# Keys and queries projected token-major, their sums of squares taken by ScalarE as running sums

## The chip, the cores and the metric

The kernel runs on one core of one Trainium2 chip, in one launch. The metric is the device time of the program in microseconds (us), the median of several executions. The core's engines are TensorE (PE in the profile; PEld are its weight loads), VectorE (DVE), ScalarE (ACT) and GpSimd (POOL); SyncE (SP) only issues DMAs here. Only TensorE, VectorE and ScalarE touch PSUM, which has 8 banks of 128 x 512 fp32.

## The reference

x has 32 sequences of 32 tokens with 512 channels (1024 tokens). A conditioning encoder and a state-space mixer give an updated x, a paged attention with a small feed-forward part gives the second update. What the change touches is the projection part of the attention:

```python
q = jnp.einsum('bsd,ed->bse', x, Wq).reshape(bsz, seqlen, HQ, D)
k = jnp.einsum('bsd,ed->bse', x, Wk).reshape(bsz, seqlen, HK, D)
v = jnp.einsum('bsd,ed->bse', x, Wv).reshape(bsz, seqlen, HK, D)
q = _rmsnorm(q, q_norm_w)        # t * rsqrt(mean(t*t) + EPS) * w, over the D = 128 channels of a head
k = _rmsnorm(k, k_norm_w)
pos = cache_seqlens[:, None] + jnp.arange(seqlen)[None, :]
q = _rope(q, pos)                # [t1*cos - t2*sin, t2*cos + t1*sin], the halves of D
k = _rope(k, pos)
```

There are HQ = 32 query heads and HK = 8 key and value heads of D = 128. Keys and values join 16 cached pages of 32 tokens for each sequence; softmax of q k / sqrt(D), times v, and an output projection follow.

## The kernel before, in words

The stages follow one another: head and encoder (to 110 us), mixer (to 236), 16 key tiles (to 335), 16 value tiles (to 380), 64 query tiles in four turns of 16 (to 598), attention (to 1132), output and feed-forward part (to 1362). There is no planner: each engine's program is written out by hand, and semaphores join them.

*Projections.* A tile is a 128 x 512 result in one of PSUM banks 0 to 3. x and the weights are split into a high and a low fp16 part, so `project` (L1627) makes 12 matmuls for it: 4 chunks of channels times high-high, high-low, low-high. For keys and queries the weights are the stationary operand and half of the tokens moves: the result is head-major, its 128 partitions the channels of one head, its 512 columns tokens. For values x is stationary and the result token-major. 512 columns of weights serve 8 tiles; `split_weights` cuts the next ones into two parts, the high on ScalarE (L737), the low on VectorE (L1128), at tiles 1 and 9 of each 16.

*Keys.* ScalarE squares the tile (L850), TensorE sums the squares over the partitions in four one-column matmuls (L1646, `key_squares`), ScalarE takes the root (L815), VectorE the reciprocal (L1269) and builds a diagonal matrix of it (L1272), TensorE spreads that over the partitions (L1654), and VectorE multiplies the rotated key by it (L1278). The rotation is three VectorE multiplications (L1262 to L1264) into two tiles of `ab`, which GpSimd adds (L600). ScalarE writes the high fp16 part (L820), VectorE the low one (L1283). Beside each tile the value cache is cut in two parts: ScalarE L837 with the DMAs L827 and L832, GpSimd L595.

*Queries.* The same, but the norm is left to the softmax: the squares (L897) are summed in 4 one-column matmuls per tile (L1697, `query_squares`) into bank 7. Rotation, GpSimd's addition (L617), high part (L886) and low part (L1312) follow, with no scaling. In turns 1 and 2 a pair of key cache pages goes along with each tile: DMA (L877), ScalarE's high part (L906), GpSimd's low part (L621). The issue of a page DMA waits, through s_kl, for an earlier page's low part.

*Head.* ScalarE applies the sines of the rotary tables (L708) and, once pkb (identity and an index row) has landed, makes tapw (L716) for the mixer, all ahead of the encoder's gelu (L726). The tables hold channel on the partitions, token on the columns.

## Time and profile before

| | us |
|---|---|
| runs, median of 3 | 1366.93 (1366.33 to 1367.98) |
| profiled execution, device time | 1364.12 |
| its span | 1362.3 |
| PE, DVE, ACT, POOL busy | 1237.0, 958.5, 721.7, 704.1 |
| mean granted clock of TensorE | 0.959 |

Groups of instructions are named by their line of the kernel before (L1632). A row of a group gives its busy time, the mean of one in ns, and the idle time ahead of it with what ended it. TensorE's matmuls overlap, so their starts or the chain tell what one costs, not its duration. Busy shares over the whole span mix stages with different limits; they are read by stage below.

### The profile page before, as it was taken

The page shows a single profiled execution, that of the slowest core. Times are in us where ns is not written, and L with a number is a line of the kernel's source. Part 1 is how long each engine was busy: PE and PEld are TensorE (multiplying, and loading weights), DVE is VectorE, ACT ScalarE, POOL GpSimd, SP SyncE. Part 2 cuts the span into 40 slices and gives each one's busy share as a digit, 9 for nine tenths or more (in the row PEclk, how much of TensorE's full clock was granted, in tenths as well). Part 3 has the DMA queues.
Part 4 walks back from the last instruction along what each step waited for, and adds up shares of the span by engine and source line. Part 5 has one row for each costly group of instructions (what it writes and reads, how often), then busy time and mean ns, then how long its engine had stood idle before and what let it go on. Part 6 is the DMA issues. An engine that isn't in the chain of part 4 may idle for free.

```text
span 1362.3 us, 33496 instructions
## 1 busy us (share of the span) xinstructions
PE 1237.0 (91%) x9846; PEld 817.8 (60%) x9846; DVE 958.5 (70%) x1835; ACT 721.7 (53%) x1371; POOL 704.1 (52%) x1105
## 2 busy tenths in 40 slices
PE   0678887887999999989999999999999998999995
PEld 0444654443456566657888888888888885444442
DVE  7546574997478999987888788788888874423235
ACT  1224553332444555337777777777777775322223
POOL 4612002553265988767777777777777760000020
PEclk9968998987999999989999999999999999999987
DMA  6200001424955665358778777777777778864001
GB/s 150 100 0 0 1 0 32 153 78 145 310 169 165 185 209 168 87 136 211 217 204 211 209 213 203 211 212 211 211 209 210 204 204 258 240 179 126 1 0 62
DMA packets 152924, 207.55 MB, mean 152 GB/s; under 512 B 16545, under 2 KB 106913, under 8 KB 152610
## 3 DMA queue, kind: packets, MB, share of 16 engines
q1 hardware_dynamic: 133746, 180.86, 47.6%
q10 hardware_dynamic: 19120, 25.96, 6.1%
q8 instruction: 31, 0.51, 0.2%
q14 instruction: 27, 0.22, 0.1%
HBM read 154.33 MB, written 52.43 MB: 152 GB/s over the span
## 4 chain that ended last, share of the span: by engine, by line
PE 79%; DVE 8%; issue 5%; ACT 2%; SPq 2%; POOL 1%; DMA 1%; POOLq 1%; ACTq 0%; DVEq 0%
PE psum L1632 14%; PE psum L1769 12%; PE psum L1819 12%; PE psum L1740 12%; PE psum L1754 8%; PE psum L1697 2%; PE psum L1772 2%; PE psum L1490 2%; PE psum L1752 1%; PE psum L1535 1%; PE psum L1622 1%; DVE ab L1263 1%; DVE ab L1264 1%; PE psum L1742 1%; PE psum L1509 1%
## 5 line engine op out<-in xcount | busy, mean ns | idle before, releaser
L1352 DVE CUSTOM_DVE_ANT_0 prob<-psum,mask,nrow 128x544 f32<-128x544 f32 x256 | 199.5, 780 | 88.5 <-PE psum L1742 86.4
L647 POOL TENSOR_SCALAR prob<-prob,ri 128x544 f32<-128x544 f32 x256 | 184.7, 722 | 105.1 <-DVE ri L1359 95.9
L1632 PE MATMUL psum<-x,w 128*128 128x512 f16 x960 | 226.2, 387 | 1.4 <-DVE vo L1303 1.4
L1740 PE MATMUL psum<-kring,q 128*128 128x512 f16 x768 | 222.5, 380 | 3.1 <-POOL kring L612 1.2
L947 ACT ACTIVATE phi<-psum 128x512 f16<-128x512 f32 (+1 forms) x256 | 166.5, 651 | 103.2 <-PE psum L1754 103.0
L1769 PE MATMUL psum<-phi,vring 128*128 128x128 f16 x2048 | 206.7, 219 | 2.3 <-DVE plo L1365 1.7
L1365 DVE TENSOR_TENSOR plo<-psum,phi 128x512 f16<-128x512 f32 (+1 forms) x256 | 193.7, 757 | 12.8 <-ACT phi L947 4.5
L939 ACT ACTIVATE prob<-prob,mx 128x544 f32<-128x544 f32 x256 | 191.8, 749 | 7.1 <-DVE mx L1352 0.5
L612 POOL COPY kring<-KT 128x256 f32 x512 | 189.9, 404 | 10.8 <-issue 3.4
L1769 PE MATMUL psum<-plo,vring 128*128 128x128 f16 x1024 | 184.7, 219 | 0.0
L1769 PEld LDWEIGHTS psum<-phi,vring 128*128 128x128 f16 x2048 | 168.1, 98 | 2.6 <-ACT phi L947 1.9
L1819 PE MATMUL psum<-wo,o 128*128 128x512 f16 x768 | 166.9, 379 | 2.7 <-DVE o L1405 2.7
L1632 PEld LDWEIGHTS psum<-x,w 128*128 128x128 f16 x960 | 96.1, 105 | 112.8 <-issue 18.9
L1754 PE MATMUL psum<-pkb,prob 128*128 128x128 f32 x1024 | 158.7, 278 | 2.6 <-POOL prob L647 2.6
L617 POOL TENSOR_TENSOR ab<-ab 128x512 f32<-128x512 f32 x64 | 115.1, 1798 | 50.5 <-DVE ab L1264 50.2
L1742 PE MATMUL psum<-kring,q 128*128 128x32 f16 x768 | 137.0, 178 | 0.0
L1819 PEld LDWEIGHTS psum<-wo,o 128*128 128x128 f16 x768 | 75.1, 98 | 91.9 <-issue 2.9
L1754 PEld LDWEIGHTS psum<-pkb,prob 128*128 128x128 f32 x1024 | 114.5, 142 | 17.9 <-POOL prob L647 2.9
L1740 PEld LDWEIGHTS psum<-kring,q 128*128 128x128 f16 x768 | 75.0, 98 | 66.7 <-issue 3.7
L692 POOL TENSOR_TENSOR x2T<-x2T,hT 128x4096 f32<-128x4096 f32 x1 | 9.3, 9326 | 181.2 <-DVE hT L1417 181.2
L1769 PEld LDWEIGHTS psum<-plo,vring 128*128 128x128 f16 x1024 | 100.2, 98 | 1.4
L897 ACT ACTIVATE stage<-psum 128x512 f32<-128x512 f32 x64 | 38.2, 597 | 115.5 <-PE psum L1632 72.3
(276 smaller groups left out, 2128.7 us busy)
## 6 DMA issues: line engine op xcount, KB each, us to landing
vring<-vc_s SPq DMA_DIRECT2D x512, 128.0 KB, 3.0
q_s<-stage SPq DMA_DIRECT2D x16, 1024.0 KB, 5.7
o_s<-oring SPq DMA_DIRECT2D x32, 512.0 KB, 2.6
q<-q_s SPq DMA_DIRECT2D x31, 512.0 KB, 3.2
oland<-o_s SPq DMA_DIRECT2D x8, 1792.0 KB, 12.6
KT<-in_vc ACTq DMA_DIRECT2D x32, 256.0 KB, 2.9
vc_s<-KT ACTq DMA_DIRECT2D x32, 256.0 KB, 3.2
wland<-in_wqT SPq DMA_DIRECT2D x8, 1024.0 KB, 8.7
```

Of the source, the lines that this page charges most:

```text
L612: pool.tensor_copy(kring[:, par, n, :], KT[:, ds(page * (HK * S), HK * S)]).then_inc(s_kc, 1)
L647: pool.tensor_scalar(prob[:, slot, :], prob[:, slot, :], ri[:, slot:slot + 1], PSCALE, ALU.mult, ALU.mult).then_inc(s_pn, 1)
L939: act.activation(prob[:, slot, :], prob[:, slot, :], ACT.Exp, bias=mx[:, slot:slot + 1], scale=-1.0, accum_out=rs[:, slot:slot + 1]).then_ ...
L947: act.activation(phi[:, half, LC * u:LC * u + LC + P * u], turned(u), ACT.Copy).then_inc(s_ph, 1)
L1352: dve.tensor_tensor_reduce(out=prob[:, slot, :], in0=score(k), in1=mask[:, k // 8 % 2, :], scale=nrow[:, k // 8 % 2, group(k):group(k) + 1 ...
L1365: dve.tensor_tensor(plo[:, half, at], turned(u), phi[:, half, at], ALU.subtract).then_inc(s_pl, 1)
L1632: mm = pe.matmul(out, lhsT=lhsT, rhs=rhs, start=(k == 0 and a + b == 0), stop=(k == KC - 1 and a == 1))
L1740: pe.matmul(s[:, 0:LC].rearrange("p (a c) -> p a c", c=S), lhsT=q, rhs=kring16[:, par, 0:NPP, l, S * g:S * g + S], start=m == 0, stop=m == 2)
L1742: mm = pe.matmul(s[:, LC:LK], lhsT=q, rhs=kring16[:, par, NPP, l, S * g:S * g + S], start=m == 0, stop=m == 2)
L1754: mm = pe.transpose(bank(4 + u)[:, P * c:P * c + P], prob[:, slot, P * c:P * c + P], G("ident"))
L1769: pe.matmul(o, lhsT=vring[:, par, c, l, D * g:D * g + D], rhs=part[:, half, at], start=(c == 0 and l == 0 and part is phi), stop=False)
L1819: mm = pe.matmul(bank(m), lhsT=o16[:, par, a, r, P * m:P * m + P], rhs=wo16[:, par, b, r, :], start=first and par + r + n == 0, stop=last ...
```

## The change

Keys and queries are projected like the values: x stationary, weights moving, and the 128 partitions of a tile are tokens, its columns 4 heads of 128 channels. The sum of squares of a head and token then lies along the columns, and ScalarE gives it with the squares: four ACTIVATE of 128 x 128 with `accum_out` replace the one of 128 x 512, each followed by an accumulator read. `key_squares`, `spread_key_scale`, `key_diagonal` and `query_squares` go. VectorE's rotation is one multiplication of 512 columns and two of 256, with token-major tables read by a broadcast over the four heads; `normalise_key` multiplies by the reciprocal as a broadcast along the columns. Attention still needs head-major operands, so TensorE turns each rotated tile with four fp32 transposes (`turn_heads`) into banks 4 to 7, two tiles behind the projection. The high and low parts are now taken from these banks.

```diff
+            def squares(out, n, sums):
+                for r in range(REP):
+                    act.activation(out[:, D * r:D * r + D], bank(n % 4)[:, D * r:D * r + D], ACT.Square, scale=1 / WSCALE,
+                                   accum_out=sums[:, r:r + 1]).then_inc(s_sq, 1)
...
-            def rotate(tile, slot, h, tab):
-                sl = slice(HALF * h, HALF * h + HALF)
-                dve.tensor_tensor(ab[:, slot, 0, :], tile, tabs[:, tab, sl], ALU.mult)
-                dve.tensor_tensor(ab[0:64, slot, 1, :], tile[64:P], tabs[64:P, tab + 1, sl], ALU.mult)
-                dve.tensor_tensor(ab[64:P, slot, 1, :], tile[0:64], tabs[0:64, tab + 1, sl], ALU.mult).then_inc(s_ab, 1)
+            def rotate(n, tab):
+                m, x, out = n % TILES, heads(bank(n % 4)), [heads(ab[:, n % 4, c, :]) for c in range(2)]
+                at = tabs[:, tab, D * m:D * m + D]
+                dve.tensor_tensor(out[0], x, bc(at, 1, [P, REP, D]), ALU.mult)
+                for lo in (0, 64):
+                    at = tabs[:, tab + 1, D * m + lo:D * m + lo + 64]
+                    ins = dve.tensor_tensor(out[1][:, :, lo:lo + 64], x[:, :, 64 - lo:D - lo], bc(at, 1, [P, REP, 64]), ALU.mult)
+                ins.then_inc(s_ab, 1)
...
+            def normalise_key(n):
                 dve.wait_ge(s_kr1, n + 1)
-                prep(dve.reciprocal(kms[:, n, :], kms[:, n, :]))
-                if n >= 2:
-                    dve.wait_ge(s_kb, n - 1)
-                dve.tensor_tensor(diag[n % 2], bc(G("ident"), 1, [P, 4, P]), bc(kms[:, n, :], 2, [P, 4, P]),
-                                  ALU.mult).then_inc(s_kr2, 1)
+                dve.reciprocal(kms[:, n, :], kms[:, n, :]).then_inc(s_kr2, 1)
+                dve.wait_ge(s_kr2, n + 1)
                 dve.wait_ge(s_add, n + 1)
-                dve.wait_ge(s_kb, n + 1)
-                dve.tensor_tensor(ab[:, n % 4, 0, :], ab[:, n % 4, 0, :], bank(4 + n % 2), ALU.mult).then_inc(s_kn, 1)
+                x = heads(ab[:, n % 4, 0, :])
+                dve.tensor_tensor(x, x, bc(kms[:, n, :], 2, [P, REP, D]), ALU.mult).then_inc(s_kn, 1)
...
+            def turn_heads(n, at, ready):
+                pe.wait_ge(ready, at + 1)
+                if not isinstance(at, int) or at >= 4:
+                    pe.wait_ge(s_po, at - 3)
+                for r in range(REP):
+                    mm = pe.transpose(bank(4 + n % 4)[:, P * r:P * r + P], ab[:, n % 4, 0, D * r:D * r + D], G("ident"))
+                mm.then_inc(s_turn, 1)
```

The last two value-side places also take two turnings: those of key tiles 14 and 15 stand behind value projections 0 and 1. The norms of the queries are gathered by token and moved in 16 small copies (`place_norms`) to where the softmax reads them; 4 of these stand ahead of the first scores on VectorE, 12 behind the fourth. In the head, the sines are taken on 512 columns in place of 1024, with token-major tables built from transposed columns; SyncE loads pkb ahead of x; ScalarE makes wbc and tapw behind the encoder.

TensorE in the key stage, two tiles in the middle (x16 and w16 are the split operands, mean_d a column, vo the squares and the diagonal). Before:

```order
L1632 MATMUL psum<-x16,w16 128x512 [waits s_ab,s_sq]
L1632 MATMUL psum<-x16,w16 128x512 x11
L1646 MATMUL psum<-mean_d,vo 128x1 [waits s_kr1,s_sq]
L1646 MATMUL psum<-mean_d,vo 128x1 x3
L1654 MATMUL psum<-vo,ones 128x512 [waits s_po,s_kr2]
L1632 MATMUL psum<-x16,w16 128x512 [waits s_ab,s_sq]
L1632 MATMUL psum<-x16,w16 128x512 x11
```

and now (pkb is the identity, ab the rotated tile):

```order
L1668 MATMUL psum<-w16,x16 128x512 [waits s_ab]
L1668 MATMUL psum<-w16,x16 128x512 x11
L1682 MATMUL psum<-pkb,ab 128x128 [waits s_po,s_kn]
L1682 MATMUL psum<-pkb,ab 128x128 x3
L1668 MATMUL psum<-w16,x16 128x512 [waits s_ab]
L1668 MATMUL psum<-w16,x16 128x512 x11
L1682 MATMUL psum<-pkb,ab 128x128 [waits s_po,s_kn]
L1682 MATMUL psum<-pkb,ab 128x128 x3
```

The squares and the spreading are gone; the four transposes wait for the scaled key (s_kn) and stand ahead of the next projection.

VectorE in the key stage, one tile and a bit. Before:

```order
L1262 TENSOR_TENSOR ab<-psum,tabs 128x512 [waits s_po,s_sq]
L1263 TENSOR_TENSOR ab<-psum,tabs 64x512
L1264 TENSOR_TENSOR ab<-psum,tabs 64x512
L1269 RECIPROCAL kms<-kms 128x4 [waits s_kr1]
L1272 TENSOR_TENSOR vo<-pkb,kms 128x512 [waits s_kb,s_prep]
L1278 TENSOR_TENSOR ab<-ab,psum 128x512 [waits s_kb,s_add]
L1283 TENSOR_TENSOR stage<-ab,stage 128x16x32 [waits s_eh]
```

and now:

```order
L1292 TENSOR_TENSOR ab<-psum,tabs 128x512 [waits s_turn,s_sq]
L1295 TENSOR_TENSOR ab<-psum,tabs 128x4x64 x2
L1300 RECIPROCAL kms<-kms 128x4 [waits s_kr1]
L1304 TENSOR_TENSOR ab<-ab,kms 128x512 [waits s_add,s_kr2]
L1309 TENSOR_TENSOR stage<-psum,stage 128x4x128 [waits s_eh]
```

The diagonal is gone from ahead of the scaling, and the scaling waits for GpSimd's addition (s_add) and the reciprocal alone.

ScalarE in the third tile of a page turn (KT is the key cache, the DMA loads the next pages). Before:

```order
L894 REGISTER_ALU
L897 ACTIVATE stage<-psum 128x16x32 [waits s_pj]
L883 REGISTER_ALU
L885 ISA [waits s_add]
L886 ACTIVATE stage<-ab 128x16x32 [waits s_qst0]
L906 ISA [waits s_land2]
L906 ACTIVATE KT<-vo 128x2x256
L876 REGISTER_ALU
L877 ISA [waits s_kl]
L877 DMA vo<-in_kcT 128x512
```

and now:

```order
L823 ACTIVATE stage,qss<-psum 128x128 [waits s_sq,s_pj]
L823 ACTIVATE stage,qss<-psum 128x128 x3
L898 ACTIVATE stage<-psum 128x4x128 [waits s_qst0,s_turn]
L918 ACTIVATE KT<-vo 128x2x256 [waits s_land2]
L889 DMA vo<-in_kcT 128x512 [waits s_kl]
L823 ACTIVATE stage,qss<-psum 128x128 [waits s_sq,s_pj]
```

Four squares stand where one stood, the high part (now from PSUM) waits for the turning (s_turn), and the page DMA with its wait for s_kl is still ahead of the next tile's squares.

## Rows read from the trace of the kernel before

**Rows 1.** The page, part 4: lines of the chain of work that ended last.

```profile
PE psum L1632 14%; PE psum L1769 12%; PE psum L1819 12%; PE psum L1740 12%; PE psum L1754 8%; PE psum L1697 2%; PE psum L1772 2%; PE psum L1490 2%; PE psum L1752 1%; PE psum L1535 1%; PE psum L1622 1%; DVE ab L1263 1%; DVE ab L1264 1%; PE psum L1742 1%; PE psum L1509 1%
```

**Rows 2.** Windows: length, busy us of PE, PEld, DVE, ACT, POOL, clock, DMA.

```profile
236.00:335.00 99.00, 79.68 (x353) 42.00 (x352) 88.38 (x112) 34.28 (x67) 51.27 (x34) 0.90 0.37 122
...
438.00:548.00 110.00, 107.14 (x621) 64.24 (x620) 99.95 (x131) 59.86 (x101) 96.10 (x62) 0.98 0.64 189
```

**Rows 3.** The chain in order: start us, us, what; query turn 2, then attention.

```profile
496.52 0.79 PE psum L1697 x8
497.31 2.61 PE psum L1632 x12
...
701.74 0.48 PE psum L1754 x4
```

**Rows 4.** Groups by form in the key stage: busy us, mean ns, idle ahead.

```profile
L1283 DVE TENSOR_TENSOR stage<-ab,stage 128x512 f16<-128x512 f32 x14 | 14.3, 1019 | 0.0
...
L1262 DVE TENSOR_TENSOR ab<-psum,tabs 128x512 f32<-128x512 f32 x16 | 11.1, 691 | 5.4 <-ACT vo L850 4.3
...
L1278 DVE TENSOR_TENSOR ab<-ab,psum 128x512 f32<-128x512 f32 x15 | 10.1, 674 | 1.5 <-PE psum L1654 1.5
```

**Rows 5.** Instructions by line: ns at minimum, median, maximum, then their stretch.

```profile
L1272 DVE TENSOR_TENSOR vo<-pkb,kms x16: 691/1646/1652, 246.8 to 329.6; 128x512 f32<-128x512 f32 x16
...
L600 POOL TENSOR_TENSOR ab<-ab x16: 1262/1266/3367, 242.2 to 326.1; 128x512 f32<-128x512 f32 x16
...
L617 POOL TENSOR_TENSOR ab<-ab x64: 1274/1774/3382, 385.7 to 601.3; 128x512 f32<-128x512 f32 x64
...
L621 POOL TENSOR_TENSOR KT<-vo,KT x32: 1145/1156/3216, 443.1 to 549.9; 128x512 f32 x32
...
L897 ACT ACTIVATE stage<-psum x64: 587/597/599, 382.9 to 598.5; 128x512 f32<-128x512 f32 x64
```

**Rows 6.** Timeline of the head, first encoder half, and the mixer's start.

```profile
34.54 0.60 PE L1502 MATMUL psum<-xs,wlo 64*128 x1
...
38.08 2.15 ACT L716 ACTIVATE tapw<-pkb,pka 128x128 f32<-128x128 f32 x7 [6.15 <-DMA pkb<-in_packb]
...
42.28 1.97 PE L1490 MATMUL psum<-pka,hbuf 128*128 128x64 f32 x8 [7.13 <-ACT hbuf L726]
...
112.28 1.28 ACT L749 ACT_TABLE_LOAD   x1 [1.86 <-POOL Ct L586]
```

**Rows 7.** Timeline of exponentials with a running sum, near the kernel's end.

```profile
1342.51 0.39 ACT L1032 ACTIVATE asc<-asc,amx 128x128 f32<-128x128 f32 x1
1342.80 0.19 ACT L1032 ACTIVATION_READ_ACCUMULATOR asc<-asc,amx 128x1 f32 x1
1342.89 0.39 ACT L1032 ACTIVATE asc<-asc,amx 128x128 f32<-128x128 f32 x1
```

**Rows 8.** Groups by form on VectorE: one of 256 columns from PSUM.

```profile
L1199 DVE TENSOR_TENSOR W<-psum,pka 128x256 f32<-128x256 f32 x4 | 1.5, 415 | 0.0
```

**Rows 9.** The chain in order: first key rotation and first value projection.

```profile
242.22 0.69 DVE ab L1262
...
335.28 43.40 PE psum L1632 x192
```

**Rows 10.** Timeline of a page turn: start us, us, engine, line, tile.

```profile
482.74 1.15 POOL L621 TENSOR_TENSOR KT<-vo,KT 128x512 f32 x1
...
484.05 0.34 ACTq L877 DMA_DIRECT2D vo<-in_kcT  x1
484.50 0.60 ACT L897 ACTIVATE stage<-psum 128x512 f32<-128x512 f32 x1 [1.08 <-POOL KT L621]
```

**Rows 11.** Groups by form in the query stage, 380 to 598 us.

```profile
L897 ACT ACTIVATE stage<-psum 128x512 f32<-128x512 f32 x63 | 37.6, 597 | 113.2 <-PE psum L1632 70.0 <-POOL KT L621 36.2 <-issue 6.9
L1128 DVE SCALAR_TENSOR_TENSOR w<-wland,w 128x2048 f16<-128x2048 f32 x7 | 21.4, 3055 | 0.0
...
L737 ACT ACTIVATE w<-wland 128x2048 f16<-128x2048 f32 x7 | 13.3, 1901 | 0.0
```

More of the change, by code:

```diff
@@ L405, in _ @@
             sp.dma_start(pka[:, :], t["packa"]).then_inc(s_pka, 16)
+            sp.dma_start(pkb[:, :], t["packb"]).then_inc(s_pkb, 16)
             for j in range(2):
@@ L707, in _ @@
             for n in range(2):
-                act.activation(turns[:, n, :], turns[:, n, :], ACT.Sin).then_inc(s_al, 1)
-            act.wait_ge(s_wz, 5)
-            for h in range(2):
-                rows = slice(BCROWS * h, BCROWS * h + 3 * DST)
-                act.activation(wbc[rows, 0:DCONV], A("convbc", 3 * DST), ACT.Copy).then_inc(s_al, 1)
-                act.activation(wbc[rows, DCONV:], A("convbbc", 3 * DST), ACT.Copy).then_inc(s_al, 1)
-            act.wait_ge(s_pkb, 16)
-            for n in range(DCONV):
-                act.activation(tapw[:, n, :], G("ident"), ACT.Copy, scale=A("convx")[:, DCONV + n:DCONV + n + 1]).then_inc(s_al, 1)
+                act.activation(trig[:, n], trig[:, n], ACT.Sin).then_inc(s_al, 1)
             with act.Fori(0, 2) as h:
@@ L730, in _ @@
                                by_batch(bank(6)), ACT.Gelu, bias=A("bdown")).then_inc(s_xm, 1)
+            act.wait_ge(s_wz, 4)
+            for h in range(2):
+                rows = slice(BCROWS * h, BCROWS * h + 3 * DST)
+                act.activation(wbc[rows, 0:DCONV], A("convbc", 3 * DST), ACT.Copy).then_inc(s_al, 1)
+                act.activation(wbc[rows, DCONV:], A("convbbc", 3 * DST), ACT.Copy).then_inc(s_al, 1)
+            act.wait_ge(s_pkb, 16)
+            for n in range(DCONV):
+                act.activation(tapw[:, n, :], G("ident"), ACT.Copy, scale=A("convx")[:, DCONV + n:DCONV + n + 1]).then_inc(s_al, 1)
             def split_weights(n, par):
@@ L892, in act_queries @@
                 for n in range(QTILES):
-                    m, r = n // 4, n % 4
-                    act.wait_ge(s_pj, KTILES + VTILES + QTILES * i + n + 1)
-                    if r == 0:
-                        act.wait_ge(s_ss, KTILES + 4 * i + m - 1)
-                    act.activation(sqr[m % 2][:, :, r, :], by_batch(bank(n % 4)), ACT.Square, scale=1 / WSCALE).then_inc(s_sq, 1)
-                    if not (isinstance(i, int) and i == 0 and n < 2):
-                        query_high(i, n - 2)
+                    at = QTILES * i + n
+                    act.wait_ge(s_pj, KTILES + VTILES + at + 1)
+                    if at >= 2:
+                        act.wait_ge(s_sq, 4 * (KTILES + at) - 4)
+                    squares(qsq[n % 2], n, qss[:, at, :])
+                    if at >= 2:
+                        query_high((at - 2) // QTILES, (at - 2) % QTILES)
                     slot = 4 + 2 * i + n // WTILES
@@ L926, in _ @@
                 act.wait_ge(s_vout[n], 16 * ((CHUNKS - n + OUT16 - 1) // OUT16))
-            with act.Fori(1, 3) as i:
+            for i in range(1, 3):
                 act_queries(i, pages=True)
@@ L1095, in rope_tables @@
             def rope_tables():
-                for n in range(4):
-                    sine = n % 2
-                    dve.wait_ge(s_al, 4 - sine)
-                    dve.tensor_scalar(tabs[:, n, :], turns[:, 1 - sine, :], A("qnw") if n < 2 else A("knw"),
-                                      A("sign") if sine else 1 / WSCALE, ALU.mult, ALU.mult).then_inc(s_tab, 1)
+                dve.wait_ge(s_al, 4)
+                dve.wait_ge(s_ang, 2)
+                for w in range(2):
+                    row = bank(7)[:, B + 64 + D * w:B + 64 + D * w + D]
+                    for n in range(2):
+                        lo, other = 64 * n, 64 - 64 * n
+                        for c in range(2):
+                            out = tabs[:, 2 * w + c, :].rearrange("p (m d) -> p m d", d=D)[:, :, lo:lo + 64]
+                            at = lo if c == 0 else other
+                            dve.scalar_tensor_tensor(out=out, in0=trig[:, 1 - c], scalar=(-1 if c == 1 and n == 0 else 1) / WSCALE,
+                                                     in1=bc(row[:, at:at + 64], 1, shape), op0=ALU.mult, op1=ALU.mult).then_inc(s_tab, 1)
             for h in range(2):
@@ L1376, in _ @@
                 masked_scores(n, 0, n)
+            for q in range(1, BPT):
+                place_norms(q)
             for n in range(3):
@@ L1485, in _ @@
             pe.matmul(bank(7)[:, 0:B], lhsT=A("bsess", SESS), rhs=onehot[:, :], start=True, stop=True).then_inc(s_bias, 1)
+            pe.wait_ge(s_masks, 4)
+            pe.wait_ge(s_pkb, 16)
+            pe.transpose(bank(7)[:, B:B + 64], cols[0:64, 0, :], G("ident", 64)[:, 0:64])
+            for n in range(2):
+                mm = pe.transpose(bank(7)[:, B + 64 + D * n:B + 64 + D * n + D], cols[:, 1 + n, :], G("ident"))
+            mm.then_inc(s_bias, 1)
             def encoder_out(n, p):
@@ L1720, in _ @@
             pe_queries(QTURNS - 1)
-            for part in range(4):
-                query_squares(QTURNS - 1, 3, part)
+            for n in range(QTILES - 2, QTILES):
+                turn_heads(n, KTILES + QTILES * (QTURNS - 1) + n, s_add)
+            pe.wait_ge(s_ab, KTILES + QTURNS * QTILES)
+            pe.wait_ge(s_po, KTILES + QTURNS * QTILES)
             def scores(n, b, k):
```

226 lines of the change are left out of this document (100 added, 126 removed).

## The prediction

> **What bounds the kernel now.** I read the chain of work that ended last first. TensorE carries most of it, the projections of line 1632 ahead [rows 1]. The windows by stage then say where that is a full engine and where it only waits: in the 99 us of the key projections VectorE is busy 88.4 us and TensorE 79.7, with a granted clock of 0.90; in the 110 us of query turns 1 and 2 TensorE is busy 107.1, VectorE 99.9 and GpSimd 96.1, all close together [rows 2]. The chain, piece by piece, shows a query tile as 2.61 us of projection and 0.79 us of squares on TensorE, a period of 3.40 us [rows 3]. So the keys are VectorE's and the queries TensorE's.
>
> A key tile on VectorE is three rotations of 0.69, a reciprocal of 0.18, the diagonal L1272, the scaling L1278 (0.67) and the low half L1283 (1.02) [rows 4]. The diagonal takes 0.69 us at its fastest and 1.65 at its median [rows 5]. The sum is about 5.6 us; 16 of them are 90 of the 99 us.
>
> **Head: -6.1 us.** Before, ScalarE waits 6.15 us for the identity in pkb, copies tapw, and only then runs the first gelu; TensorE's first output product starts at 42.28, though its second input product had ended at 35.14 [rows 6]. The change moves the pkb load ahead of x and the copies behind the encoder, so that product can follow at 35.2: 7.1 us. The halved sine chain gains nothing here: VectorE waits for ScalarE's first two functions in both. The copies (2.15 us, with 0.6 for wbc) now stand where ScalarE idled 1.86 us ahead of the mixer's table load [rows 6], so 0.9 to 1.0 comes back. x lands later by pkb's 0.33 MB, hidden by GpSimd's lead over TensorE; without that cover up to 2 us more are lost. Bounds -8 to -3.
>
> **New prices.** *Squares:* the one similar row is an exponential with a running sum on 128x128: starts 0.38 to 0.39 us apart, the 0.19 us accumulator read mostly under the next [rows 7]. Four take 1.55 and the last read 0.1, so the rotation starts 1.62 us after the squares, where one pass of 0.60 and a gap gave 0.64: +1.0. The upper bound, reads not overlapped, is 4 x (0.39 + 0.19) = 2.3 us.
> *Rotation:* one of 512 columns (0.69) and two of 256 (0.415 each by L1199 [rows 8]): 1.53, with gaps, for 2.1: -0.55.
> *Turning:* four fp32 transposes take 0.48 us on the chain [rows 3]; they replace 0.79 of squares in a query tile, which becomes 3.06 to 3.1 us of TensorE.
> *Key scaling:* the multiply by kms now reads two SBUF tensors, as the diagonal did, and starts just behind GpSimd's addition, as the diagonal did; I take 1.65, bounds 0.69 and 1.65. The low halves now read PSUM and one SBUF tensor: 0.69 to 0.73, for 1.02 in the keys.
> *GpSimd's addition:* a median of 1.27 us in the keys, where the diagonal gave way; in the queries a median of 1.77, a minimum of 1.27 [rows 5], and there it starts with the two-SBUF L1312. That partner now reads PSUM, so I take 1.27.
> The Trainium skill ("GPSIMD Engine Reference", section "8. Key points") says that GpSimd shares its SBUF interfaces with VectorE and contends with two-SBUF-input instructions. By that rule the key scaling stays at 1.65 and the query addition falls to 1.27; without it they would be 0.69 and 1.77. The diagonal's two levels agree with it; the addition's are in its sense.
>
> **Keys and values: -20.4 us.** VectorE's sum becomes 1.53 + 0.18 + 1.65 + 0.72 with gaps, 4.2 us. A second loop is as long: rotation 1.53, reciprocal and scaling 1.85, transposes 0.5, the next projection 2.61, squares 1.62 and handovers 0.2 span two tiles, 8.3 / 2 = 4.15. ScalarE's work (1.55 + 0.27 + 0.60 + 0.62, about 3.1, and DMA issues) and GpSimd's (about 2.9) fit. From the first rotation to the first value projection there were 93.1 us [rows 9]. Now: 1.0 for the squares, 14 x 4.2 = 58.8, two weight splits on VectorE at 2.3 = 4.6, scaling and turning of tile 13 behind rotation 14, 4.0, and 2 for projections at the lower clock level: 70.4, so -22.7. The values then take in the last two turnings (0.9) and a wait for the scaling of tile 14 (1.3): +2.2. What had stood alone at the end of the keys now lies beside the values. With a period of 3.9 to 5.0 the block gives -25 to -9.
>
> **Queries: -5.0 us.** Turn 0: 16 x 2.61 + 14 x 0.45 = 48.1, and two weight splits that hold up the rotation and so the turning, 1.4 each: 50.9; before, 51.1 from the stage's start at 380.1 to the end of its last squares. Turns 1 and 2 carry the page split, and their loop matters: ScalarE may issue a page load only after GpSimd's previous page pass, and its squares stand behind that issue; 0.6 us passes from the pass's end to the squares [rows 10]. Two tiles hold squares 1.62, rotation 1.53, addition 1.27, page pass 1.15, 0.6: 6.2, so 3.1 a tile, just at TensorE's 3.06. But each of the four weight splits (ScalarE 1.90, VectorE 3.06 on average [rows 11]) stretches a page pass to 3.2 [rows 5] and delays the loop by some 2.4; before, the 3.40 of TensorE hid that. 32 x 3.1 + 9.6 = 108.8 against 109 from the squares of tile 16 to those of tile 48 [rows 2]: nothing; the 7 us by which tile 16 comes late for its pages stay. Turn 3 has no page work: 15 x 3.06 + 1.4, less 2 by which TensorE is ahead, 45.3 against 50.9 (the last squares start at 598.5 [rows 5]): -5.6. From the last squares to the last query store +1.0 - 0.55 - 0.5 and 0.65 for the turn: +0.6. The placing of the norms on VectorE (16 copies of about 0.2) lies beside SyncE's page loads for the first batches; uncovered it costs up to 3. Attention itself is unchanged.
>
> **Sum.** The profiled execution took 1364.1 us (span 1362.3); 1364.1 - 6.1 - 20.4 - 5.0 = 1332.6. The median of the runs is 2.8 above it: 1336.
>
> **Rivals.**
> A, *the addition stays at 1.77*: the page loop is 6.7 / 2 = 3.35, +0.25 x 32 = 8: 1344. For it, GpSimd's spans are rough. 0.15.
> B, *TensorE's clock*: the keys' projections are 2.61 of 4.2 us, and stretches of the keys already show 0.90 on average [rows 2]. At the lower level throughout, a projection is 5.2 and the loop (8.3 + 3.1) / 2 = 5.7, today's period: +24, 1360; half of that, 1348, is likelier. 0.13. The Trainium skill ("TensorE: Matmul & The Clock Gate", "Part 4: PE-mode transpose") says that transposes do not count as busy time for the clock the way matmuls do, which speaks for B; in attention, 1.00 stands with transposes among many matmuls, which cannot refute it.
> C, *splits absorbed, key scaling unhindered*: the loops catch up and the key period falls to 3.9: 1336 - 6 - 5 = 1325. 0.13.
> D, *slower: ScalarE becomes the bound.* If accumulator reads are not overlapped, squares take 2.3. A page tile is then 2.3 + 0.60 + 0.62 + 0.24 + 0.34 for the issue = 4.1, +32 over the two turns; turn 0 +12, the keys +11: 1391. It costs more than all gains from squares of about 2.0 us on. Against it stand the starts 0.39 apart [rows 7]. 0.07.
> E, *nothing moves*: the longer lag of squares, addition, turning and low half costs in TensorE's waits what the keys give: 1367. Four banks a side speak against. 0.04.
>
> **Numbers.** The forecast has 0.48. 1318 to 1358 takes in A, C and most of B, and the key and head bounds. A measurement tells 0.2%, 2.7 us, from no change. Faster 0.89, same 0.03, slower 0.08.
>
> **What would show it.** Right: first gelu near 33 us; key tiles 4.2 us apart with the kms multiply near 1.65 and the values starting some 28 us earlier; query additions near 1.27; page-turn tiles 3.1 apart with a dent at each split; turn 3 at 3.06. Wrong: squares over 0.45 us each (D), a granted clock well under 0.90 in the keys (B), additions at 1.77 (A). The forecast fails if ScalarE turns up behind most waits of the page turns.

## The result, and the profile after

| | before | changed |
|---|---|---|
| runs, median (us) | 1367.03 | 1309.57 (1307.10 to 1313.75) |
| profiled execution, device time | 1364.12 | 1308.82 |
| its span | 1362.3 | 1307.0 |

The ratio is 0.9582, 95% interval 0.9556 to 0.9608: 57 us faster. The forecast had 1336 in a range of 1318 to 1358, so the sign was right, but the gain forecast (31 us) was little more than half of the measured one: the time lies below the range. In the profiled executions 55.3 us of span are gone, where the sum had 31.5. By the starts of TensorE's first instruction of each stage they lie as follows:

| stretch, from the first instruction of a stage to that of the next | before | changed | difference | forecast |
|---|---|---|---|---|
| start to mixer | 112.10 | 105.58 | -6.5 | -6.1 |
| mixer to keys | 124.09 | 121.98 | -2.1 | 0 |
| keys to values | 98.89 | 71.28 | -27.6 | keys and values together |
| values to queries | 45.01 | 45.80 | +0.8 | -20.4 |
| queries to first scores | 224.79 | 201.01 | -23.8 | -5.0 |
| attention to output projection | 534.84 | 538.34 | +3.5 | 0 |
| the rest | 222.6 | 223.0 | +0.4 | 0 |

So most of the miss is in the queries (18.8 us) and a good part in the keys (6.4 with the values). The page of the changed kernel, busy times and the lines of the chain:

```profile
PE 1190.1 (91%) x9497; PEld 773.9 (59%) x9497; DVE 874.5 (67%) x1845; ACT 759.3 (58%) x1931; POOL 664.4 (51%) x1104
...
PE psum L1749 13%; PE psum L1828 13%; PE psum L1778 13%; PE psum L1668 12%; PE psum L1763 9%; PE psum L1781 2%; PE psum L1682 2%; PE psum L1526 2%; PE psum L1571 2%; PE psum L1761 2%; DMA vn_s<-vo 1%; PE psum L1658 1%; PE psum L1565 1%; PE psum L1751 1%; DVE ab L1304 1%
```

TensorE's share of the span is unchanged at 91% (1190.1 of 1307.0 us, before 1237.0 of 1362.3); VectorE lost 84 us of work, ScalarE gained 38. The squares on TensorE, line L1697, are gone from the chain, and the turning (L1682) stands there with 2%. The windows by stage (keys, values, queries; columns as in [rows 2]):

```profile
227.56:298.84 71.28, 54.50 (x249) 25.83 (x248) 58.76 (x89) 39.64 (x173) 46.68 (x32) 0.93 0.41 138
298.84:344.64 45.80, 42.87 (x202) 19.48 (x199) 21.27 (x29) 19.71 (x34) 14.73 (x11) 1.00 0.92 305
344.64:545.65 201.01, 194.98 (x1025) 104.80 (x1026) 142.81 (x263) 137.20 (x624) 141.16 (x123) 1.00 0.59 178
```

The keys are no longer VectorE's: it is busy 58.8 of 71.3 us and TensorE 54.5, so something else sets that period. In the queries TensorE is busy 195.0 of 201.0 us. The chain near the end of query turn 1, which answers to [rows 3]:

```profile
436.66 0.44 PE psum L1682 x4
437.10 2.59 PE psum L1668 x12
```

A query tile is 2.59 + 0.44 = 3.03 us of TensorE where it was 3.40. 64 x 0.37 = 23.7 us is the size of the stage's gain (23.8), though not tile by tile. By the starts of the projections, turns 2 and 3 gained 6.0 and 5.6 us, page turn 2 as much as a turn without pages. Turn 0 gained 3.3, and turn 1 gained 8.7, 2.8 of them because TensorE waits less at the first page tiles. The new prices in four lines, each with its minimum, median and maximum in ns (as [rows 5]): the key scaling L1304, GpSimd's addition in the queries L623, and the squares L823 with their accumulator reads:

```profile
L1304 DVE TENSOR_TENSOR ab<-ab,kms x16: 847/1772/1778, 239.1 to 303.0; 128x512 f32<-128x512 f32 x16
...
L623 POOL TENSOR_TENSOR ab<-ab x64: 1260/1267/1277, 350.1 to 542.2; 128x512 f32<-128x512 f32 x64
...
L823 ACT ACTIVATE stage<-psum x256: 267/277/367, 347.5 to 540.4; 128x128 f32<-128x128 f32 x128
L823 ACT ACTIVATION_READ_ACCUMULATOR stage<-psum x256: 194/211/300, 347.7 to 540.5; 128x1 f32 x128
```

The addition came down from 1.77 to 1.27 as forecast; the scaling stayed at the diagonal's upper level and above it, 1.77. The timeline of the first key tile's squares on ScalarE, with the rotation that waits for them:

```profile
230.36 0.28 ACT L823 ACTIVATE vo<-psum 128x128 f32<-128x128 f32 x1 [1.18 <-PE psum L1668]
230.54 0.19 ACT L823 ACTIVATION_READ_ACCUMULATOR vo<-psum 128x1 f32 x1
230.63 0.27 ACT L823 ACTIVATE vo<-psum 128x128 f32<-128x128 f32 x1
230.79 0.20 ACT L823 ACTIVATION_READ_ACCUMULATOR vo<-psum 128x1 f32 x1
230.88 0.28 ACT L823 ACTIVATE vo<-psum 128x128 f32<-128x128 f32 x1
...
231.13 0.28 ACT L823 ACTIVATE vo<-psum 128x128 f32<-128x128 f32 x1
...
231.29 0.22 ACT L823 ACTIVATION_READ_ACCUMULATOR vo<-psum 128x1 f32 x1
...
231.61 0.69 DVE L1292 TENSOR_TENSOR ab<-psum,tabs 128x512 f32<-128x512 f32 x1 [3.08 <-ACT vo L823]
```

The squares start 0.25 us apart, not 0.39, and the rotation starts 1.25 us after them (forecast 1.62). And ScalarE's squares in page turn 1, tiles 22 to 24 of the 64 (counted from 0), between two weight splits, with GpSimd's page pass ahead of each:

```profile
414.57 1.16 POOL L627 TENSOR_TENSOR KT<-vo,KT 128x512 f32 x1
...
416.20 0.28 ACT L823 ACTIVATE stage<-psum 128x128 f32<-128x128 f32 x1 [0.56 <-POOL KT L627]
...
417.32 1.16 POOL L627 TENSOR_TENSOR KT<-vo,KT 128x512 f32 x1
...
418.95 0.28 ACT L823 ACTIVATE stage<-psum 128x128 f32<-128x128 f32 x1 [0.60 <-PE psum L1668]
...
420.03 1.16 POOL L627 TENSOR_TENSOR KT<-vo,KT 128x512 f32 x1
...
421.66 0.28 ACT L823 ACTIVATE stage<-psum 128x128 f32<-128x128 f32 x1 [0.56 <-PE psum L1668]
```

The profile names GpSimd's page pass as the releaser of the first alone, and TensorE's projection, which ended at nearly the same time, for the others. But all three start 0.47 us behind the end of a page pass (415.73, 418.48, 421.19): this is the page loop that the prediction described. It turns at 2.72 us a tile, below TensorE's 3.03, not at 3.1. TensorE's projections of tiles 23 and 24 in the chain:

```profile
415.92 2.59 PE psum L1668 x12
418.94 2.59 PE psum L1668 x12
```

They end at 418.51 and 421.53, and the squares start 0.44 and 0.13 us later. At tile 19, behind the first split, it had been 2.7 us. TensorE waited once for the loop (1.05 us, ahead of tile 21); otherwise the loop catches up 0.3 us a tile, and it stands at TensorE again when the next split comes.

### The profile page after: what moved, and what is told of

Read it like the earlier page. It is cut to its first block, busy times and chain, and to the rows that moved or that the text cites. A ratio compares the mean times of both kernels' runs of the same rounds, so it can differ in the third digit from the quotient of the medians.

```text
span 1307.0 us, 32996 instructions
## 1 busy us (share of the span) xinstructions
PE 1190.1 (91%) x9497; PEld 773.9 (59%) x9497; DVE 874.5 (67%) x1845; ACT 759.3 (58%) x1931; POOL 664.4 (51%) x1104
## 4 chain that ended last, share of the span: by engine, by line
PE 81%; DVE 7%; issue 3%; ACT 3%; POOL 2%; ACTq 2%; DMA 1%; POOLq 1%; SPq 0%; DVEq 0%
PE psum L1749 13%; PE psum L1828 13%; PE psum L1778 13%; PE psum L1668 12%; PE psum L1763 9%; PE psum L1781 2%; PE psum L1682 2%; PE psum L1526 2%; PE psum L1571 2%; PE psum L1761 2%; DMA vn_s<-vo 1%; PE psum L1658 1%; PE psum L1565 1%; PE psum L1751 1%; DVE ab L1304 1%
## 5 line engine op out<-in xcount | busy, mean ns | idle before, releaser
L1668 PE MATMUL psum<-w,x 128*128 128x512 f16 x1152 | 265.4, 383 | 2.2 <-DVE vo L1328 2.2
L1668 PEld LDWEIGHTS psum<-w,x 128*128 128x128 f16 x1152 | 113.7, 99 | 125.2 <-issue 6.1
L623 POOL TENSOR_TENSOR ab<-ab 128x512 f32<-128x512 f32 x64 | 81.1, 1267 | 56.3 <-DVE ab L1295 56.0
L823 ACT ACTIVATE stage<-psum 128x128 f32<-128x128 f32 x256 | 67.4, 282 | 61.7 <-PE psum L1668 45.2
```

Of the source, the lines that this page charges most:

```text
L1668: mm = pe.matmul(out, lhsT=lhsT, rhs=rhs, start=(k == 0 and a + b == 0), stop=(k == KC - 1 and a == 1))
```

## The experiments

All start from the changed kernel. Since totals scatter by some us (below), the stretches of each profile are compared; "K+V" is from the first key to the first query projection, "Q" from there to the first scores, "A" the attention.

| kernel | first key projection at | K+V | Q | A | median |
|---|---|---|---|---|---|
| before | 236.2 | 143.9 | 224.8 | 534.8 | 1367.0 |
| changed | 227.6 | 117.1 | 201.0 | 538.3 | 1309.6 |
| changed, again | 232.2 | 118.0 | 201.1 | 538.1 | 1311.5 |
| six squares in the queries | 232.2 | 118.5 | 209.5 | 537.1 | 1320.9 |
| six squares in the keys | 232.2 | 129.2 | 201.4 | 537.6 | 1323.3 |
| query low half from SBUF | 232.9 | 118.1 | 209.0 | 537.7 | 1319.4 |
| queries turned twice | 232.5 | 117.3 | 225.7 | 538.0 | 1337.4 |
| keys turned three behind | 228.2 | 109.2 | 201.0 | 536.5 | 1300.3 |
| the same, low half first | 228.4 | 105.0 | 201.5 | 537.1 | 1300.4 |
| the same, again | 232.0 | 103.7 | 201.0 | 536.5 | 1297.0 |
| norms placed by ScalarE | 227.7 | 115.3 | 201.0 | 536.5 | 1309.3 |
| the last two together | 232.1 | 103.6 | 201.1 | 536.6 | 1296.8 |
| head copies ahead | 228.8 | 114.6 | 202.7 | 538.4 | 1311.4 |

**Was the page loop wrong, or only its prices?** My theory after the result: the loop was right, the four squares were priced 0.4 us too high. Two more squares a tile bring ScalarE back to the forecast's price.

```diff
+                if extra is not None:
+                    for r in range(2):
+                        act.activation(extra[:, D * r:D * r + D], bank(n % 4)[:, D * r:D * r + D], ACT.Square,
+                                       scale=1 / WSCALE, accum_out=extra[:, 2 * D + r:2 * D + r + 1])
                 for r in range(REP):
...
```

> The changed kernel with two more squares of 128x128 (with running sums that nobody reads) ahead of the four of every query tile: ScalarE's squares take 1.5 us and more a tile, which is the price that the prediction had taken for four. Theory 1, the prediction's page loop was right and only its prices were too high: at 1.25 + 0.5 us of squares, 1.35 of rotation, 1.27 addition, 1.16 page pass and 0.5 handover the loop is 5.95 us for two tiles, just under TensorE's 3.03 a tile, so there is no room left to catch up after a weight split, and the page turns lose some 10 us (4 to 14): about 1320. Theory 2, TensorE alone sets the queries and ScalarE has room: +1 us, 1311. Theory 3, ScalarE is the bound already: 64 x 0.5, +32, 1341.

Q rose by 8.5 us (median 1320.9 for 1309.6). GpSimd's page passes between two splits:

```profile
420.58 1.17 POOL L627 TENSOR_TENSOR KT<-vo,KT 128x512 f32 x1
...
423.28 1.16 POOL L627 TENSOR_TENSOR KT<-vo,KT 128x512 f32 x1
...
426.57 1.17 POOL L627 TENSOR_TENSOR KT<-vo,KT 128x512 f32 x1
```

Two tiles take 426.57 - 420.58 = 5.99 us, where the expectation worked out 5.95. From the squares of tile 16 to those of tile 48 the run needs 101.7 us, the changed kernel 96.0; the rest of the 8.5 is 0.9 in turn 0, 0.5 in tile 16, 0.4 in the last turn and 1.0 behind it. Theory 1 holds: of the 13.1 us that turns 1 and 2 gained, the price of the squares alone takes 5.7 back. It does not take back the rest. In turn 2 TensorE's projections of 16 tiles take 51.0 us for 48.4, which is 1.3 us for each of the two splits, where the forecast's sum had put 2.4 for each. So that sum had a second term too large: TensorE does not wait for a split in full even when the loop has almost no room.

**Is TensorE then the bound of the queries?**

```diff
-                for r in range(REP):
+                for r in list(range(REP)) * (2 if ready is s_add else 1):
                     mm = pe.transpose(bank(4 + n % 4)[:, P * r:P * r + P], ab[:, n % 4, 0, D * r:D * r + D], G("ident"))
```

> The changed kernel with the four transposes of every query tile issued twice. Theory 1, TensorE alone sets the period of the queries: 64 x 0.44 us more, the stage from the first query projection to the first scores goes from 201.0 to 229 us, 1338. Theory 2, another engine's loop is close to TensorE's 3.03 us a tile: a part of it hides, +10 to +20.

Its chain in query turn 2:

```profile
503.27 0.87 PE psum L1682 x8
504.14 2.59 PE psum L1668 x12
```

The turning doubled to 0.87 and Q rose by 24.7 us of 27.5 (64 x 0.43). Some 3 us hid, 2.1 of them in TensorE's waits at the first page tiles, which are gone in this run. TensorE bounds the queries, with the page loop 0.3 us a tile under it.

**Why 0.25 and not 0.39?** The added instructions, by kind (source, function, bias, running sum):

```diff
+            kinds = [(G("ident"), ACT.Exp, amx[:, 0:1], True), (G("ident"), ACT.Square, None, True),
+                     (bank(7)[:, 0:P], ACT.Square, None, True), (bank(7)[:, 0:P], ACT.Exp, amx[:, 0:1], True),
+                     (bank(7)[:, 0:P], ACT.Square, None, False), (G("ident"), ACT.Square, None, False)]
```

> The changed kernel with 48 more ScalarE instructions of 128x128 behind the last exponentials, in groups of eight: exponential with bias and running sum from SBUF, square with sum from SBUF, square with sum from PSUM, exponential with bias and sum from PSUM, square without sum from PSUM and from SBUF. None is in place and nothing reads them. They ask why the squares start 0.25 us apart where the exponentials of the kernel before started 0.39 us apart. Theory 1, the source: PSUM 0.25, SBUF 0.39, whatever the function. Theory 2, the function or its bias: exponentials 0.39, squares 0.25. Theory 3, the exponentials were in place: all groups 0.25. The time grows by 48 x 0.25 to 0.4, 12 to 19 us, and that of table loads of 1.28 us.

One execution took 1327.1 us. The timeline of ScalarE, two neighbours of each of the four kinds with a sum, then the squares from PSUM without one:

```profile
1297.25 0.39 ACT L1057 ACTIVATE oland<-pkb,amx 128x128 f32<-128x128 f32 x1
...
1297.63 0.39 ACT L1057 ACTIVATE oland<-pkb,amx 128x128 f32<-128x128 f32 x1
...
1300.23 0.29 ACT L1057 ACTIVATE oland<-pkb 128x128 f32<-128x128 f32 x1
...
1300.52 0.29 ACT L1057 ACTIVATE oland<-pkb 128x128 f32<-128x128 f32 x1
...
1302.52 0.26 ACT L1057 ACTIVATE oland<-psum 128x128 f32<-128x128 f32 x1
...
1302.77 0.26 ACT L1057 ACTIVATE oland<-psum 128x128 f32<-128x128 f32 x1
...
1305.63 0.39 ACT L1057 ACTIVATE oland<-psum,amx 128x128 f32<-128x128 f32 x1
...
1305.98 0.39 ACT L1057 ACTIVATE oland<-psum,amx 128x128 f32<-128x128 f32 x1
...
1307.00 1.45 ACT L1057 ACTIVATE oland<-psum 128x128 f32<-128x128 f32 x8
```

The starts are 0.385 us apart for the exponential from SBUF with a bias column, 0.29 for the square from SBUF without one, 0.25 for the square from PSUM, 0.34 for the exponential from PSUM. Without a sum eight squares from PSUM take 1.45 us in all. So 0.04 us are the source and 0.09 the exponential with its bias column; being in place costs nothing. Neither theory 1 nor theory 2 was enough alone, and whether it is the function or the bias column the groups don't separate. The Trainium skill has both parts: "Perfetto Trace Analysis", section "Optimizing Scalar/DVE Operations", states about 93 ns of access for ScalarE on SBUF and 51 on PSUM, 42 ns apart, and "ScalarE: Activation LUTs", section "What ACT_TABLE_LOAD costs", adds some 93 ns for a pointer operand such as a bias column. The trace agrees with both sizes. An estimate from these two figures and the row of the exponentials (0.385 - 0.093 - 0.042) gives the squares 0.25.

**What sets the keys?**

> The changed kernel with two more squares (sums that nobody reads) ahead of the four of every key tile only. Theory 1, the key period of 3.88 us is half of a loop over two tiles (projection, squares, rotation, scaling, turning): 0.5 more in the loop is 0.25 a tile, +3.5 us, 1313. Theory 2, VectorE's own sum of 3.8 us is the bound: no more than +0.5, 1310. Theory 3, the parts stand one behind the other in every tile: +0.5 a tile, +7, 1317.

The edit is that of the queries' extra squares, on the key tiles. TensorE, two key tiles:

```profile
299.85 0.66 PE L1686 MATMUL psum<-pkb,ab 128*128 128x128 f32 x4 [2.00 <-DVE ab L1308]
300.34 4.44 PE L1672 MATMUL psum<-w,x 128*128 128x512 f16 x12
304.61 0.60 PE L1686 MATMUL psum<-pkb,ab 128*128 128x128 f32 x4
305.05 2.75 PE L1672 MATMUL psum<-w,x 128*128 128x512 f16 x12
309.81 0.66 PE L1686 MATMUL psum<-pkb,ab 128*128 128x128 f32 x4 [2.00 <-DVE ab L1308]
```

From one turning that waits for the scaling to the next but one: 309.81 - 299.85 = 9.96 us for two tiles, 7.76 in the changed kernel. 0.5 of the 2.2 is the added work, once in two tiles as theory 1 says. The other 1.7 is one projection in two that took 4.44 us where 2.75 is usual: the granted clock of the 67.8 us from the first key projection on was 0.82 (0.93 in the keys of the changed kernel), that is, TensorE stood for a part of them at the lower of its two levels. Ahead of the slow ones between the splits it had waited 2.00 us, where the changed kernel's waits there are 0.51 and 0.75 us. Such a wait does not always do it: behind the last one shown, at 309.81, the projection took 2.75 us. The window, columns as in [rows 2]:

```profile
232.20:300.00 67.80, 49.05 (x198) 22.64 (x197) 47.15 (x71) 39.49 (x193) 37.82 (x26) 0.82 0.35 117
```

K+V rose by 11 us (129.2 for 118.0), three times the expected 3.5; the loop was right, the clock's answer to it was in no theory. It is rival B of the prediction, in part, met here in a profile. It does not come in every execution: the profiled one took 1326.0 us, the others 1326.2, 1320.5 and 1310.8, with mean granted clocks of 0.951, 0.953, 0.955 and 0.964. The last is 1 us above the changed kernel, so the totals don't separate the expected 3.5 us from the clock.

**Can the loop be cut?** Turning a key three tiles behind its projection lets the loop span three tiles.

```diff
-                if n >= 2:
-                    turn_heads(n - 2, n - 2, s_kn)
+                if n >= 3:
+                    turn_heads(n - 3, n - 3, s_kn)
```

(and in the same way the high and low halves and the turnings beside the values)

> The changed kernel with the key tiles turned three tiles behind their projection instead of two (the last three turnings stand behind the first three value projections). The loop that the projections wait for then spans three tiles, 7.8 / 3 = 2.6 us a tile, and no longer binds. Theory 1, the two-tile loop holds the keys and VectorE is close behind it: the period goes from 3.88 to VectorE's 3.77, and the stalls of 5.1 and 3.9 us of TensorE behind the weight splits shrink: the stretch from the first key projection to the first value projection, 71.3 us, becomes 66 to 69. Theory 2, VectorE alone binds: 71 as before. In the sum -2 to -5 us or nothing; the last turnings give back about 0.5 in the values.

K+V fell by 8 us to 109.2, somewhat more than expected. The turnings are 3.02 us apart in the first tiles, where the projections run ahead, then 3.75: VectorE's own sum. The median is 1300.3.

**Is the scaling slow for GpSimd's sake?** VectorE's order in a key tile:

```diff
                 if n < KTILES:
                     ...
+                if n >= 3:
+                    key_low(n - 3)
                 if 1 <= n <= KTILES:
                     normalise_key(n - 1)
-                if n >= 2:
-                    key_low(n - 2)
```

> As the run with keys turned three tiles behind, and in addition VectorE takes the low half of key tile n-3 between the rotation and the key scaling. The scaling (1.77 us against 0.69 and less for other instructions of its size) now starts 0.7 us after GpSimd's addition instead of with it. Theory 1, VectorE's two-SBUF-input instruction waits until GpSimd's addition of 1.27 us has ended and then needs 0.5: the scaling falls to about 1.1, VectorE's tile to 3.1 us, the key period to 3.1 to 3.3 where TensorE has 3.03, and the key stretch of 71.3 us to 58 to 62: 1298 to 1301. Theory 2, the scaling is slow for its own form (a broadcast operand, two SBUF inputs) and not for GpSimd: it stays at 1.77, the period at 3.8, and the time where the run before it lies.

The changed kernel first, GpSimd and VectorE in one key tile:

```profile
255.91 1.26 POOL L606 TENSOR_TENSOR ab<-ab 128x512 f32<-128x512 f32 x1 [1.16 <-DVE ab L1295]
255.95 1.77 DVE L1304 TENSOR_TENSOR ab<-ab,kms 128x512 f32<-128x512 f32 x1
...
257.14 1.60 POOL L601 TENSOR_TENSOR KT<-KT 128x512 f16<-128x512 f32 x1
```

The addition and the scaling start together; the scaling ends 0.54 us after the addition. Now the kernel with the low half first, and its scaling by the distribution:

```profile
255.76 1.27 POOL L606 TENSOR_TENSOR ab<-ab 128x512 f32<-128x512 f32 x1 [0.51 <-DVE ab L1295]
...
256.39 1.18 DVE L1304 TENSOR_TENSOR ab<-ab,kms 128x512 f32<-128x512 f32 x1
...
256.99 1.61 POOL L601 TENSOR_TENSOR KT<-KT 128x512 f16<-128x512 f32 x1
...
L1304 DVE TENSOR_TENSOR ab<-ab,kms x16: 692/1176/1774, 240.0 to 291.6; 128x512 f32<-128x512 f32 x16
```

The scaling starts 0.63 us after the addition and ends 0.54 after it again: 1.18 us, its median, where it had been 1.77, and 0.69 at its fastest. The projections start 3.03 us apart in most tiles, TensorE's own period; VectorE's rotations are 3.17 and 3.33 apart by turns, close behind. Theory 1 holds: the scaling waits for the end of the instruction that GpSimd has begun. GpSimd's own page pass behind it (L601) takes 1.60 for 1.15 in both, so each waits for the other. K+V is 105.0; the median 1300.4 did not show the 4 us, and so it was run again.

> Keys turned three tiles behind with the low half ahead of the scaling, once more with more rounds, since its profile showed a key stretch 4 us shorter than that of the three-tile distance alone while the medians were equal (1300.38 and 1300.34). Expected against the changed kernel of the same set: from the first key projection to the first query projection 105.0 us for 117.1, so -12 us (1297 to 1301). If the gain were lost again behind the keys: -9.

K+V 103.7 us and a median of 1297.0 (1294.9 to 1302.5): the gain is 14 us against the changed kernel in the same set, 1311.5.

**And the addition in the queries?**

```diff
-                dve.tensor_tensor(qo16[h][:, 4 * m:4 * m + 4, 1, :, :], turned_heads(at), qo16[h][:, 4 * m:4 * m + 4, 0, :, :],
+                dve.tensor_tensor(qo16[h][:, 4 * m:4 * m + 4, 1, :, :],
+                                  G("iota").rearrange("p (r b s) -> p b r s", r=REP, s=S), qo16[h][:, 4 * m:4 * m + 4, 0, :, :],
                                   ALU.subtract).then_inc(s_po, 1)
```

> The changed kernel with the low half of the queries taken from a constant tile in SBUF instead of the turned tile in PSUM, so that VectorE's instruction again has two SBUF inputs beside GpSimd's addition (the queries' low halves are wrong numbers; the time is what is read). Theory 1, the two engines hold each other up over SBUF: the addition goes from a median of 1.27 us back to about 1.77 as before the change, VectorE's low half gets longer where it starts behind the addition, the page loop loses its slack: additions near 1.77, +2 to +10 us. Theory 2, the addition's 1.27 has another cause (the token-major operands): it stays at 1.27, and the time at 1309.5.

The addition and the low half in that kernel, by distribution:

```profile
L623 POOL TENSOR_TENSOR ab<-ab x64: 1258/1646/1729, 356.4 to 555.8; 128x512 f32<-128x512 f32 x64
...
L1337 DVE TENSOR_TENSOR stage<-pkb,stage x64: 675/682/1751, 363.5 to 559.1; 128x512 f16<-128x512 f32 x64
```

The addition went from a median of 1.27 to 1.65 us and Q rose by 8.0, the low half itself stayed at 0.68. The price that rival A feared comes with the partner's second SBUF input, and the move of that operand to PSUM is what took it away. This is the rule of "GPSIMD Engine Reference", section "8. Key points", of the Trainium skill, that was weighed in the prediction, now shown from both engines.

**The start of attention.** From the first scores to the first transposition the changed kernel spends 13.5 us (545.65 to 559.16), the one before 9.1 (604.88 to 613.99). On VectorE and GpSimd:

```profile
554.83 2.91 DVE L1396 COPY nrq<-qss 32x64 f32<-32x64 f32 x12
...
557.77 0.28 DVE L1377 RECIPROCAL ri<-rs 128x1 f32<-128x1 f32 x3
...
558.23 1.68 POOL L653 TENSOR_SCALAR prob<-prob,ri 128x544 f32<-128x544 f32 x2 [5.47 <-DVE ri L1377]
...
559.16 1.11 PE L1763 MATMUL psum<-pkb,prob 128*128 128x128 f32 x4 [4.05 <-POOL prob L653]
```

12 copies of norms stand ahead of the reciprocals, and GpSimd waits 5.47 us for the first. ScalarE makes the copies instead:

```diff
+            act.wait_ge(s_rms, 2)
+            for q in range(BPT):
+                for r in range(REP):
+                    act.activation(nrq[S * r:S * r + S, :].rearrange("p (m b g) -> p b g m", b=BPT, g=HK)[:, q],
+                                   qss[S * q:S * q + S, :, :].rearrange("p (g m) r -> p r g m", m=TILES)[:, r],
+                                   ACT.Copy).then_inc(s_ang, 1)
...
-            for q in range(1, BPT):
-                place_norms(q)
```

> The changed kernel with the 16 copies that place the queries' norms made by ScalarE, which idles there for 6.5 us, in place of VectorE. Between the first scores (545.65) and the first transposition of attention (559.16) the changed kernel spends 13.5 us, the kernel before 9.1 (604.88 to 613.99), and 12 copies (2.9 us) stand on VectorE ahead of the first reciprocal that GpSimd waits for. Theory 1, the copies are that difference: the 13.5 us fall to about 10.5, and attention (538.3 us against 534.8 before) to 535.5: -3 us. Theory 2, the attention's start is hidden by later work or is TensorE's clock: the stretch shortens, the span of attention stays at 538.

The stretch fell to 11.1 us, A to 536.5; but two other kernels without this edit also had 536.5. The median is 1309.3. With both edits:

> Keys turned three tiles behind, the low half ahead of the scaling, and the norms placed by ScalarE. Theory 1, the placement costs what the first stretch of attention shows: first scores to first transposition 11.1 us for 13.1, -2 us against the same kernel without it. Theory 2, attention takes it back: equal within 1 us. Against the changed kernel of the same set -12 to -14: near 1297.

1296.8 (1293.6 to 1300.1) against 1297.0 without the norms, A 536.6 against 536.5: attention takes the 2 us back, and theory 2 holds. Against before this best kernel has a ratio of 0.9494 (0.9468 to 0.9519), the changed one in the same set 0.9592 (0.9571 to 0.9613).

**The head.**

```diff
                 act.activation(trig[:, n], trig[:, n], ACT.Sin).then_inc(s_al, 1)
+            act.wait_ge(s_wz, 4)
+            for h in range(2):
+                rows = slice(BCROWS * h, BCROWS * h + 3 * DST)
...
+            act.wait_ge(s_pkb, 16)
+            for n in range(DCONV):
+                act.activation(tapw[:, n, :], G("ident"), ACT.Copy, scale=A("convx")[:, DCONV + n:DCONV + n + 1]).then_inc(s_al, 1)
```

> The changed kernel with the copies wbc and tapw put back ahead of the encoder's first gelu, the load of pkb left early. Theory 1, as the prediction has it, the seven and four copies (2.15 + 0.6 us) hold up the first gelu in full, the encoder follows it, and 1.0 of it returns behind the encoder: the mixer's first product starts at about 107.3 where it started at 105.4 to 106.5, +1.7 us. Theory 2, the encoder is held by GpSimd's splitting of x by then, and catches up: +0 or less.

The first gelu starts at 35.79 us, the kernels with the copies behind have it at 34.45 to 35.46, and the mixer starts at 106.5, where they have 105.4 to 108.0; the median is 1311.4, the changed kernel's in the same set 1311.5. As theory 2 has it, nothing is left at the mixer, though why was not looked into. The place of the copies was worth nothing that can be seen; what remains for the -6.5 us is the early landing of pkb, or another edit of the head. Neither was undone by itself, so this cause is argued and not shown.

**How much the totals scatter.**

> The changed kernel once more, as the measure for the other three runs of this set. In the profiles so far the first key projection starts either at 227.6 to 228.4 us or at 232.2 to 232.9 us in kernels that are alike up to there, and TensorE's granted clock in the stages ahead differs between them. Theory 1, this is the clock's own course and says nothing of the edits: this run lies between 1307 and 1316, its parts behind the first key projection as before (117.1 us to the first query projection, 201.0 to the first scores, 538 to the first output projection, 223 to the end). Theory 2, it belongs to edits or chips: 1309.6 within 1 us.

1311.5 us (1309.1 to 1314.0), the first key projection at 232.2 where the profile above had 227.6, and K+V, Q, A and the rest within 0.9 us of it. Of these 4.6 us 1.2 stand ahead of the mixer already, and 3.4 lie in it (125.4 for 122.0 us). In the 25 us from 105 us on the granted clock was 0.80 here and 0.86 there. So theory 1: this play belongs to no edit, and the part in the mixer goes along with the clock. The keys have such play too. In two kernels whose keys are the changed kernel's (norms placed by ScalarE, head copies ahead) K+V is 115.3 and 114.6 us, where the others have 117.1 to 118.5: the projection behind the second weight split took 2.75 us in them and 4.97 in the changed kernel (granted clock in the keys 0.98 for 0.93). Differences of 3 us in K+V are therefore no finding; the 8 and 12 us of the three-tile distance and the new order are.

## Why the prediction was wrong, step by step

- **What bounds the kernel**: right. The keys were VectorE's, the queries TensorE's.
- **Head, -6.1**: -6.5 to the mixer, and the first gelu at 34.45 us (forecast near 33), its product at 35.19 (forecast 35.2). That the total came so near is partly luck: the changed head reaches the mixer at 105.4 to 108.0 us in the profiles here, -4 to -7. The split of it was off, as the place of the copies made no difference. The mixer's 2.1 us lie inside the play of the same code (122.0 to 125.4).
- **New prices, squares**: this is the step that failed. "Four take 1.55", taken from the exponentials of [rows 7], measured 1.05 us to the end of the fourth and 1.15 with its last read; the rotation starts 1.25 us behind their start, not 1.62. The row was of another source, and of a function with a bias column. Two more squares in each query tile put 8.5 of the 23.8 us back.
- **Rotation 1.53**: 0.60 and 0.75, 1.35. **Turning 0.48**: 0.44. **Key scaling 1.65**: 1.77, at the upper end, for the reason given. **Addition 1.27**: 1.27. **Low halves 0.69 to 0.73**: 0.68.
- **Keys, 70.4 us from the first rotation to the first value projection**: 67.2 (231.61 to 298.84). The period is 3.88 where 4.2 stood. The second loop, given as 4.15, is the bound: with the measured prices 1.25 + 1.35 + 1.95 + 0.5 + 2.6 and 0.1 are 7.76 over two tiles, 3.88. VectorE's sum, which the text named first, is 3.75, as the run with three tiles of distance shows. Two errors offset each other in the 70.4: the period was too long by 0.3 a tile, and the two weight splits with the slow projection behind each cost 10.6 us (rotations 6.3, 6.3, 6.9 and 6.6 us apart), where the sum had 4.6 + 2. The start of the keys gave 2.0 us more, the values cost 0.8 for 2.2.
- **Queries, turns 1 and 2, "nothing"**: -13.1 (96.0 for 109.1 us from the squares of tile 16 to those of tile 48). The loop is 1.25 + 1.35 + 1.27 + 1.16 and 0.4, 5.43 us for two tiles, 2.72 a tile, and a split delays it by 2.1. Over eight tiles 8 x 2.72 + 2.1 = 23.9 is less than TensorE's 24.2, so the splits, which the sum added in full (9.6 us), are absorbed. The forecast stood at 3.1 a tile against 3.06, at the very edge, where the price of the squares alone decides between -13.1 and -7.4 (the run with six), and the splits in full make it nothing; it took the sum at its face and gave the other side of the edge, rival C, 0.13.
- **Turn 0, 50.9 us**: 48.7. **Turn 3, 45.3**: 45.4. The 5.9 us for tile 16's pages were 7.8 before.
- **Attention unchanged, up to 3 us for the norms**: +3.5 in this profile; the copies explain 2.4 us of its first stretch, and attention gives them back when they go.
- **Rivals**: A and D are refuted by the 1.27 us and the 0.25 us. C was the nearest, with 1325, still 15 us too slow. Its absorbed splits and its key period of 3.9 are what happened, but the period came from the squares and the rotation, not from an unhindered scaling. B did not happen here (0.93 in the keys), but did in the profile with half a us more in each key tile.

## What to carry to other kernels

Price an instruction by a row with the same source, function form and operands, not by one of the same size; where there is none, ask what each difference costs before the nearest row is used as the value. When two loops come out within a few per cent of each other, the gain of the change hangs on that comparison: state the price at which it tips, and let the range take in both sides. Where VectorE has two SBUF inputs, look at what GpSimd has begun just before: putting an instruction with a PSUM operand between them took 0.6 us off each scaling here, for a swap of two lines. Profile a kernel more than once before a difference of 3 us is put down to an edit.

## What was not expected of the hardware

- ScalarE's accumulator reads (0.19 to 0.21 us) do not lengthen the chain of squares beyond 0.09 us each: eight squares with a sum start 0.25 us apart, eight without take 1.45 us.
- More waiting on TensorE can cost its clock: in the profiled execution 0.5 us more in the loop of the keys cost 1.1 us a tile, 0.25 by the loop and the rest by projections of 4.44 us, partly at the lower level. Another execution of the same kernel took 15 us less.
- VectorE's two-input instruction and GpSimd's take turns whole: 1.77, 1.18 and 0.69 us for the same scaling, by how much of GpSimd's 1.27 us is left when it starts.
